# Residual kept by image columns, gates in 64x64 tiles, results copied out on VectorE, and a seventh centring bank

**Trace summary.** One profiled execution on the slowest core, in us unless ns is written; L12 is line 12 of the kernel. 1 busy time (PEld: TensorE's weight loads), 2 busy tenths in 40 slices (PEclk: granted clock), 3 DMA queues, 4 the chain that ended last, 5 costly groups with the idle time before them and its releaser, 6 DMA issues.

```text
span 355.7 us, 15764 instructions
## 1 busy us (share of the span) xinstructions
PE 322.4 (91%) x6970; PEld 208.1 (59%) x6970; DVE 261.9 (74%) x439; ACT 236.2 (66%) x445; POOL 131.5 (37%) x118
## 2 busy tenths in 40 slices
PE   4947889999999999999999999999976999996994
PEld 3733436766767676767667677677544344432563
DVE  0863258978978888788889898888567499998262
ACT  2336457667766685776677677767528699896393
POOL 2004254664456446544654664564124000000000
PEclk9986699999999999999999999999998799998999
DMA  8500000000000000000000000000000000000023
GB/s 223 193 0 2 0 5 5 4 4 4 4 5 5 4 5 4 6 2 6 5 4 5 4 4 4 6 4 4 4 3 2 0 1 0 0 2 0 29 89 118
DMA packets 9106, 6.77 MB, mean 19 GB/s; under 512 B 464, under 2 KB 8784, under 8 KB 9040
## 3 DMA queue, kind: packets, MB, share of 16 engines
q1 hardware_dynamic: 8768, 5.65, 5.2%
q10 hardware_dynamic: 272, 0.13, 0.1%
HBM read 3.68 MB, written 2.10 MB: 16 GB/s over the span
## 4 chain that ended last, share of the span: by engine, by line
PE 74%; DVE 13%; ACT 7%; issue 4%; DMA 1%; POOL 0%; SPq 0%; DVEq 0%
PE st_both L756 16%; DVE rden L595 9%; PE num_den L835 6%; PE bank L856 5%; PE num_den L846 5%; PE bank L866 5%; PE bank L936 4%; PE st_both L769 4%; PE bank L821 3%; PE bank L814 3%; PE s_both L708 3%; PE st_both L925 3%; PE s_both L740 2%; PE s_both L880 2%; PE s_both L944 2%
## 5 line engine op out<-in xcount | busy, mean ns | idle before, releaser
L300 POOL TENSOR_TENSOR arena<-kT,mat 128x512 bf16<-128x512 f32 x64 | 65.3, 1041 | 112.8 <-ACT kT L369 112.8
L350 ACT ACTIVATE arena<-st_both 128x1024 f32<-128x1024 f32 x64 | 65.6, 1024 | 60.5 <-PE st_both L769 60.1
L588 DVE TENSOR_REDUCE neg_max<-s_both 128x16 bf16<-128x1024 f32 x64 | 78.4, 1224 | 30.4 <-PE s_both L740 29.8
L756 PE MATMUL st_both<-arena,kT 32*64 32x256 f32 x1024 | 73.0, 395 | 3.1 <-ACT arena L350 2.5
L595 DVE RECIPROCAL rden<-num_den 128x128 f32<-128x128 f32 x64 | 60.8, 953 | 16.0 <-PE num_den L846 14.8
L304 POOL TENSOR_TENSOR arena<-qT,mat 128x1024 f32<-128x1024 f32 x32 | 60.6, 1894 | 0.0
L835 PE MATMUL num_den<-arena 128*32 128x64 f32 x2048 | 41.8, 221 | 3.6 <-issue 1.3
L756 PEld LDWEIGHTS st_both<-arena,kT 32*64 32x64 f32 x1024 | 33.0, 132 | 14.1 <-ACT arena L350 3.6
L846 PE MATMUL num_den<-arena,mat 128*32 128x128 f32 x1024 | 40.5, 276 | 0.2
L835 PEld LDWEIGHTS num_den<-arena 128*32 128x32 f32 x2048 | 34.4, 110 | 8.1 <-DVE rden L595 6.3
L369 ACT ACTIVATE kT<-bank,vec 64x256 f32<-64x256 f32 x64 | 30.1, 470 | 4.4 <-PE bank L857 2.8
(11 more groups left out here) (119 smaller groups left out, 500.2 us busy)
## 6 DMA issues: line engine op xcount, KB each, us to landing
gate<-x SPq DMA_DIRECT2D x8, 256.0 KB, 4.9
out<-o_sb SPq DMA_DIRECT2D x7, 256.0 KB, 2.3
mat<-mats SPq DMA_DIRECT2D x1, 739.0 KB, 6.0
th_raw<-bmats SPq DMA_DIRECT2D x1, 672.0 KB, 6.7
mat<-mats SPq DMA_DIRECT2D x1, 128.0 KB, 2.2
out<-o_sb SPq DMA_DIRECT2D x1, 128.0 KB, 1.9
out<-o_sb ACTq DMA_DIRECT2D x1, 128.0 KB, 2.3
vec<-vecs SPq DMA_DIRECT2D x1, 5.0 KB, 5.5
```

The costliest lines, as they stand in the source:

```text
L300: nc.gpsimd.tensor_tensor(kbd_v[l][:, :, half], by_head(kT[l])[:, :, half], head_only[:, :, half], ALU.mult).then_inc(k_bd[l], 1)
L350: act.activation(P_row[:, v], st_both[:], ACT.Exp).then_inc(exp_done[l], 1)
L588: nc.vector.tensor_reduce(neg_max[:, :, v * 2 * QH:(v + 1) * 2 * QH], s_both[:].rearrange("p s (c k) -> p s c k", k=WTOK), AX.X, ALU.max, ...
L756: mm(st_win[rows_of[i // 2], i % 2, par], kT[l][quad[i], at_w], qbd_v[l][quad[i], :, at_w], start=par == 0, stop=False)
```

**Old kernel.**

| What | Value |
|---|---|
| Time, median of three runs (range) | 356.57 us (355.04 to 358.34) |
| The profiled execution's own time; its span | 358.53 us; 355.7 us |
| Busy: TensorE, VectorE, ScalarE, GpSimd | 322.4, 261.9, 236.2, 131.5 us |
| First gate product begins (L925) | 276.28 us |
| Input product on VectorE, 128x512 (L649) | 673 ns, 8 times |
| Silu of the input gate (L425) | 688 to 702 ns, 8 times |
| Residual copied by columns on ScalarE (L436) | 733 ns, 8 times |
| Result copied out on ScalarE (L472) | 598 ns, 8 times |
| Residual add, 128x144 (L576) | 308 ns |

**Task.**

```python
x = x + L0(gn(x))        # two rounds of windowed attention (8x8 windows, 8 heads), the second one shifted
x = x + L1(gn(x))        # the gated scan:

inp  = silu(x @ Wi + bi); gate = silu(x @ Wg + bg)
lam  = sigmoid(x @ Wl + bl)
inp  = (1 - lam) * inp
hiddens = bidir(inp, lam, 0) + bidir(inp, lam, 1)      # h = lam*h + inp, both ways, along images' axis and rows
feat = (hiddens - mean) * rsqrt(var + 1e-5) * gamma + beta       # over the 64 channels
out  = feat * gate @ Wo + bo
```

**Patch.**

`x2` is laid out by column pair, image and row instead of by image, column pair and row. The projection's transposes read it directly, and the copy `x2_cols` with its bias goes; the output bias is now a constant of 128x128 that is added when the result is copied out. That copy moves from ScalarE to VectorE. The forget and input gates are computed in four 64x64 products; those of the input gate put their output in the other half of the partitions, and ScalarE's silu of it, now two instructions of 64 partitions, crosses it back. Column 6 is centred in bank 2 instead of bank 4, and the projection's output moves from bank 2 to bank 4.

```diff
-        gate_ps, hc_ps = [b[:] for b in bank[0:4]], [bank[i][:] for i in (4, 5, 6, 7, 0, 1, 4, 5)]
-        out_ps, var_ps = gate_ps[2], gate_ps[3]
+        gate_ps, hc_ps = [b[:] for b in bank[0:4]], [bank[i][:] for i in (4, 5, 6, 7, 0, 1, 2, 5)]
+        out_ps, var_ps = hc_ps[0], gate_ps[3]
...
-        x2_v = x2[:].rearrange("p (g i e r) -> p g i r e", g=2, i=PAIRS, r=SIDE)
-        x2_by_col = x2[:].rearrange("p (b k r) -> p b k r", k=COLS, r=SIDE)
-        x2_img = x2[:].rearrange("p (b t) -> p b t", t=HALF_TOK)
+        x2_v = x2[:].rearrange("p (e g i r) -> p g i r e", g=2, i=PAIRS, r=SIDE)
+        x2_img = x2[:].rearrange("p (k b r) -> p b k r", b=IMAGES, r=SIDE)
+        xn2_img = xn2.rearrange("p (k b r) -> p b k r", b=IMAGES, r=SIDE)
...
             def residual(step, slot):
                 act.wait_ge(xt_done, step + 1)
-                act.activation(x2_img.rearrange("p (g i) t -> p g i t", g=2)[:, :, bass.ds(step * 2, 2), :],
-                               bank[slot][:].rearrange("p (g i t) -> p g i t", g=2, i=2), ACT.Copy).then_inc(res_in, 1)
+                to = x2[:].rearrange("p (k g j) -> p g k j", k=COLS, g=2)[:, :, :, step * 2 * SIDE:(step + 1) * 2 * SIDE]
+                for g in range(2):
+                    act.activation(to[:, g], bank[slot][:, g * TOK:(g + 1) * TOK].rearrange("p (k j) -> p k j", k=COLS),
+                                   ACT.Copy).then_inc(res_in, 1)
...
             for b in xn2_act_images:
-                cs = slice(b * HALF_TOK, (b + 1) * HALF_TOK)
-                act.activation(xn2[:, cs], x2[:, cs], ACT.Identity, bias=shift2[:, b:b + 1],
+                act.activation(xn2_img[:, b], x2_img[:, b], ACT.Identity, bias=shift2[:, b:b + 1],
                                scale=rstd2[:, b:b + 1]).then_inc(xn2_act, 1)
...
-                act.activation(raw[k % SLOTS], gate_ps[(3 * k + 1) % 4], ACT.Silu, bias=V["bi"]).then_inc(lig_sb, 1)
+                act.activation(raw[k % SLOTS][0:64, :], gate_ps[(3 * k + 1) % 4][64:128, :], ACT.Silu,
+                               bias=V["bi"][0:64, :])
+                act.activation(raw[k % SLOTS][64:128, :], gate_ps[(3 * k + 1) % 4][0:64, :], ACT.Silu,
+                               bias=V["bi"][64:128, :]).then_inc(lig_sb, 1)
...
-            def residual_by_col(k):
-                act.activation(by_image(x2_cols[:, k * CTOK:(k + 1) * CTOK]), x2_by_col[:, :, k], ACT.Identity,
-                               bias=V["bout"]).then_inc(x2_cols_done, 1)
...
-            def results(k):
-                act.wait_ge(out_done, k + 1)
-                wait(act, stored[k % 2], DMA_INC * (k // 2))
-                act.activation(o_sb[k % 2][:], out_ps, ACT.Copy).then_inc(o_done, 1)
...
+            def results(k):
+                dve.wait_ge(out_done, k + 1)
+                wait(dve, stored[k % 2], DMA_INC * (k // 2))
+                nc.vector.tensor_tensor(o_sb[k % 2][:].rearrange("p (j c) -> p j c", j=BLOCKS),
+                                        out_ps.rearrange("p (j c) -> p j c", j=BLOCKS),
+                                        M["bout_rows"][:, None, :].broadcast_to([128, BLOCKS, 128]),
+                                        ALU.add).then_inc(o_done, 1)
...
             for k in range(1, COLS):
                 gated(k)
+                if k >= 2:
+                    results(k - 2)
+            results(COLS - 2)
+            results(COLS - 1)
...
             def gates(k):
-                for j, w in enumerate(("wl", "wi", "wg")):
-                    n = 3 * k + j
-                    wait(pe, lig_sb, n - 3)
-                    mm(by_image(gate_ps[n % 4]), M[w], xn2_by_col[:, :, k], start=True, stop=True).then_inc(lig_done, 1)
+                wait(pe, lig_sb, 3 * k - 2)
+                for rows, to_i in zip(rows_of, other_rows):
+                    mm(gate_ps[3 * k % 4][rows, :], M["wl"][rows, rows], xn2_col(k)[rows, :], start=True, stop=True)
+                    last = mm(gate_ps[(3 * k + 1) % 4][to_i, :], M["wi"][rows, rows], xn2_col(k)[rows, :],
+                              start=True, stop=True)
+                last.then_inc(lig_done, 2)
+                wait(pe, lig_sb, 3 * k - 1)
+                mm(gate_ps[(3 * k + 2) % 4], M["wg"], xn2_col(k), start=True, stop=True).then_inc(lig_done, 1)
 
             def centred(k):
-                if 4 <= k < 6:
+                if 4 <= k < 7:
                     wait(pe, lig_sb, 3 * COLS - 8 + k + 1)
-                elif k >= 6:
-                    wait(pe, normed_done, k - 5)
+                elif k == 7:
+                    wait(pe, normed_done, 2)
...
-                wait(pe, x2_cols_done, k + 1)
...
-                    mm(out_ps[:, cs], x2_cols[:, at], M["ident"], start=True, stop=False, is_transpose=True)
+                    mm(out_ps[:, cs], x2[:, at], M["ident"], start=True, stop=False, is_transpose=True)
...
             variance(0)
+            centred(6)
             variance(1)
-            centred(6)
             variance(2)
             project(0)
             centred(7)
```

More of the change, by code:

```diff
@@ L52 @@
         ("wg", 128), ("wout", 128), ("head_rows", QH), ("den_cols", 2 * 32), ("of_pair", 2),
-        ("group_half", 64), ("group_both", 128), ("center", 128), ("mean", 128))
+        ("group_half", 64), ("group_both", 128), ("center", 128), ("mean", 128), ("bout_rows", 128))
 BMATS = (("ident_b", WTOK), ("shift_rows", NWIN * WTOK), ("region", NWIN * WTOK), ("other_region", NWIN * WTOK),
@@ L106, in conv_preact_kernel @@
         SCANS = 2 * IMAGES * LEN_R + 2 * SIDE * LEN_B
-        ARENA = SLOTS * SCANS + 2 * IMAGES * HALF_TOK
+        ARENA = SLOTS * SCANS + IMAGES * HALF_TOK
         FIRST = slice(0, PAIRS - 1)
@@ L127, in conv_preact_kernel @@
         fwd_b, bwd_b = ([part(SIDE * LEN_B) for _ in range(SLOTS)] for _ in range(2))
-        x2_cols = part(IMAGES * HALF_TOK)
         xn = {l: sb(f"xn{l}", [128, TOK]) for l in LAYERS}
@@ L178, in conv_preact_kernel @@
         stat2_done = sem("stat2_done")
-        biased, xn2_done, xn2_act, xn2_pool, x2_cols_done = (
-            sem(n) for n in ("biased", "xn2_done", "xn2_act", "xn2_pool", "x2_cols_done"))
+        biased, xn2_done, xn2_act, xn2_pool = (sem(n) for n in ("biased", "xn2_done", "xn2_act", "xn2_pool"))
         lig_done, lig_sb, lamr_sb, lamb_sb, inp_done, inpb_sb, scan_done = (
@@ L310, in _ @@
             for b in xn2_pool_images:
-                cs = slice(b * HALF_TOK, (b + 1) * HALF_TOK)
-                nc.gpsimd.tensor_scalar(xn2[:, cs], x2[:, cs], rstd2[:, b:b + 1], shift2[:, b:b + 1],
+                nc.gpsimd.tensor_scalar(xn2_img[:, b], x2_img[:, b], rstd2[:, b:b + 1], shift2[:, b:b + 1],
                                         ALU.mult, ALU.add).then_inc(xn2_pool, 1)
@@ L447, in _ @@
             gates_in(1)
-            act.wait_ge(y_out[2], PAIRS * 4)
             for k in range(2, COLS):
@@ L451, in _ @@
                 inputs_by_row(k - 1)
-                residual_by_col(k - 2)
             act.preload_act_table_set("natural_log_exp_and_others")
@@ L475, in _ @@
             squares(1)
-            for k in range(COLS - 2, COLS):
-                residual_by_col(k)
-            for t in range(1, COLS + 3):
+            for t in range(1, COLS + 1):
                 if 1 <= t <= COLS:
@@ L484, in _ @@
                     reciprocals(t - 1)
-                if t >= 3:
-                    results(t - 3)
             act.wait_ge(o_done, COLS)
@@ L506, in windows_in @@
                                       bank[2 + slot][:].rearrange("p (i t) -> p i t", i=2)).then_inc(win_in, 1)
-                dve.wait_ge(res_in, step + 1)
+                dve.wait_ge(res_in, 2 * step + 2)
                 for g in range(2):
@@ L510, in windows_in @@
                         b = step * 2 + i + g * PAIRS
-                        last = nc.vector.bn_stats(stats[:, bass.ds(b, 1), :], x2_img[:, bass.ds(b, 1), :])
+                        last = nc.vector.bn_stats(stats[:, b], x2_img[:, b])
                 last.then_inc(stat_done, 1)
@@ L550, in xn2_images @@
                 for b in images:
-                    cs = slice(b * HALF_TOK, (b + 1) * HALF_TOK)
-                    nc.vector.tensor_scalar(xn2[:, cs], x2[:, cs], rstd2[:, b:b + 1], shift2[:, b:b + 1],
+                    nc.vector.tensor_scalar(xn2_img[:, b], x2_img[:, b], rstd2[:, b:b + 1], shift2[:, b:b + 1],
                                             ALU.mult, ALU.add).then_inc(xn2_done, 1)
@@ L578, in add_residual @@
                 for g in range(2):
-                    nc.vector.bn_stats(stats[:, bass.ds(n + g * PAIRS, 1), :],
-                                       x2_img[:, bass.ds(n + g * PAIRS, 1), :]).then_inc(stat2_done, 1)
+                    nc.vector.bn_stats(stats[:, n + g * PAIRS], x2_img[:, n + g * PAIRS]).then_inc(stat2_done, 1)
             by_half_unit = lambda t: t[:].rearrange("p (v q) -> p v q", v=2)
@@ L694, in _ @@
                 if step >= 2:
-                    pe.wait_ge(res_in, step - 1)
```

(19 more changed lines are left out.)

**Estimate beforehand.** TensorE was taken to pace the first half of the last 80 us, with VectorE taking over after the change. The sum was 356.6 - 4.5 + 3.5, about 355.6 us, between 351.5 and 359.5.

**Effect.** Change in run time: +0.93%.

The changed kernel takes 362.04 us (median of 20 runs, 358.34 to 364.64); the kernel before takes 357.96 us over 20 runs beside it. The ratio of the times is 1.0093, with a 95% interval of 1.0068 to 1.0118: slower by 0.9%, some 3.3 us. The profiled execution has a span of 360.1 us, 4.4 us more than that of before.

A forecast was written before the change was run, and what follows sets the result against it.

The forecast's parts named there:

- The tail loses 3.5 us: After the last centring: result copy on VectorE waits behind two operations, 3.1 us a column against 2.4; five columns lose 3.5 us.
- TensorE sets the pace in the first half of the stage, and a column costs 6.0 us: First half of the last 80 us: three gate and four centring products on TensorE, 2.57 + 3.43 = 6.0 us a column.
- Four 64x64 tiles take the time of one product, 0.86 us: Forget and input gates on TensorE: four tiles save 0.86 us a column, 6.0 to 5.15 us; VectorE then paces at 5.3.
- ScalarE swaps a 0.7 us column copy for a 0.7 us silu: ScalarE in the gates: one 0.7 us column copy goes and a second 0.7 us silu comes, per column.
- The scans end 2 to 3 us earlier and the last centring starts 4 us earlier: Gates, scans and centring: scans end 2 to 3 us earlier, and the last centring starts about 4 us earlier.
- The seventh bank fills TensorE's gap: Centring of column 6 can start before the first normalised column, filling TensorE's gap there; no separate size given.
- The rival with 361 us: Residual's 2 KB strides slow VectorE in sixteen attention rounds, and the tail loses clock in new gaps: 361 us; slower, 0.18.

**Why the prediction was wrong.**

The main cause of the slowdown is the result copy on VectorE, placed behind the gated products of a later column while the projection has one output bank. It lengthens the tail by 5.2 us, from 16.58 to 21.75 us. (The tail runs from variance 3, TensorE's variance product of column 3 of columns 0 to 7, to the start of the last result copy.) Three runs show it. With the copy back on ScalarE (and the output bias left out) the tail fell from 21.75 to 16.94 us, and the kernel took 0.9924 of the time before; with the copy alone moved in the kernel before, its tail grew from 16.58 to 21.58 us and its time to 1.0168; and with nothing but the order on VectorE swapped, copy first, the tail was 17.14 us and the time 0.9943. The last of these shows that it is the order, and not the 0.69 us of work.

The prediction gave 355.6 us, 351.5 to 359.5; the measured median was 362.04. Some 1.4 us of this gap are the base: the three runs that the prediction knew had a median of 356.57, and 20 runs gave 357.96. It forecast a gain of 4.5 us ahead of the tail and a loss of 3.5 us in it. The profiles show a gain of 2.1 us, from the first gate product to variance 3 (59.50 to 57.39 us), and a loss of 5.2 us. About 1 us of the gap stays without a place. Its steps, one by one:

- *The tail loses 3.5 us.* The mechanism was right: the copy behind two operations of 0.75 us that wait for the exponential, and a cycle of two columns. So was its period, forecast as 3.1 us a column (its five terms add up to 6.3 us for two columns, where it wrote 6.2) and measured as 3.17 between copies, against 2.4 before. The term that was too small is the sum over columns. It counted only the longer period. But the first copy in the cycle was itself late, 4.31 us after variance 3 began, where it had been 2.64 us. From this copy to the sixth (of column 5) the loss is 12.66 - 9.43 = 3.2 us, the late first copy adds 1.7 and the last two copies 0.3: 5.2 us.
- *TensorE sets the pace in the first half of the stage, and a column costs 6.0 us.* This step failed. VectorE's scans along the images, which begin once a column, stood 5.27 us apart between most columns already before the change; in the middle two gaps were longer, 5.61 and 5.98 us. The 6.0 us were TensorE's load for one column's gates and centring (6.01 measured), but it had run three columns of gates ahead, and VectorE's scans set most of the pace. So a cheaper product could save about 1 us in the middle, and not 0.7 us in each of eight columns.
- *Four 64x64 tiles take the time of one product, 0.86 us.* This was too cheap: 1.02 us passed until the next product began, and TensorE's load fell to 5.51 us a column and not to 5.15. With the silu in two in both kernels, the tiles gave back 2.2 us against full products, 1 of it ahead of the first scan of column 0 along the images.
- *ScalarE swaps a 0.7 us column copy for a 0.7 us silu.* This step failed as well, and it turned the gates' part into a loss. The column copies began only with the third column, while VectorE waits for ScalarE in the first two, where the second silu is pure addition. A silu of 64 partitions takes 0.69 us, as one of 128 does, and in the changed kernel it starts 0.70 us behind its neighbour where full activations follow at 0.57. With full gate products, a second silu made the stretch up to variance 3 longer by 3.8 us (55.77 to 59.55), some 3.2 of them its own by an estimate from another run, whose gates also began at the lower clock. Together the tiles and the two silus cost 1.6 us by the traces (57.39 against 55.77), about 1.0 us by estimate without the clock's part. With both undone, the kernel took 1.0002 of the time before (0.9958 to 1.0046); this kernel had the late copy still, and a tail of 21.75 us.
- *The scans end 2 to 3 us earlier and the last centring starts 4 us earlier.* Counted from the first gate product, the last pair of scans began 0.6 us earlier (49.26 against 49.82 us) and the last centring 2.1 us earlier (53.95 against 56.06). The prediction's sum takes 4.5 us for this part, 0.5 more than its working gives.
- *The seventh bank fills TensorE's gap.* This was right. Put into the kernel before alone, it made the stretch up to variance 3 shorter by 1.9 us and the time 0.9953. About 1.7 us of what it saved between variances 0 and 3 was a clock that didn't fall in the gap: there the centring of column 6 and the variance ahead of it took 1.1 and 0.6 us longer before.
- *The rival with 361 us: the column layout slows VectorE in attention, and the tail loses clock.* Its number came close, by other ways. The residual's largest add takes 298 or 299 ns on average before and after, and its statistics 285 ns. The clock in the changed kernel's tail was 1.00. Whether the layout costs anything else ahead of the gates stays open: they began 1.2 us later in the changed kernel's profile, but between 274.08 and 278.25 us in others of the same attention code. In all five profiles with the column layout the clock fell to the lower level in the last part of attention, and in none of the three without; the last part of attention, from the same wait of TensorE to the first gate, took 14.0 to 15.2 us in the five and 12.8 to 13.0 in the three. No run tests the layout alone.

The Trainium skill, "ScalarE: Activation LUTs", section "What ACT_TABLE_LOAD costs", gives an activation's time by its elements in a partition, at one element a cycle in each lane, and says that activations back to back overlap by about 93 ns. The trace agrees on the first (0.69 us for 64 partitions as for 128) and, for full activations, nearly on the second: they start 0.57 us apart and last 0.68. Beside the halves of 64 partitions in the changed kernel there was no overlap, 0.70 us from start to start with 0.69 us each, and there the measurement decides.

**What to carry to other kernels.**

A copy that frees the only buffer of a loop belongs where its engine meets it as soon as it is ready: ahead of work that itself waits, even if that engine looks idle enough. Before a product is made cheaper, look at the intervals between the starts of the engine that consumes it, since the load of a busy engine need not be the pace. Splitting ScalarE's silu by partitions added a second one of the same 0.69 us, and this counted most in the first columns, where no other work had been taken off the engine yet.

**What the runs showed of the hardware.**

Four products of 64x64 on the four quarters of TensorE began within 0.02 us of each other (277.48 to 277.50 us) and ran side by side. At the full clock such a set took 1.02 us until the next product began, where a full product takes 0.86. The Trainium skill, "TensorEngine Tiling (Array Packing)", section "The Solution", has 64x64 tiles as four independent ones, and the trace agrees.

The clock of TensorE answered to gaps differently from run to run. The first gate products ran at the lower level, 1.2 GHz, in all eight profiles: for 3.6 to 4.0 us in the three where it had fallen early (0.50 from 274.0 us in the kernel before, 2.3 us ahead of its gates), and for 5.1 to 5.7 us in the other five (1.00 until 276.5 us in the changed kernel, 1.0 us ahead of its gates). And after the same idle time of 2.00 us ahead of variance 0, the changed kernel kept the full clock, while the kernel with only VectorE's order swapped fell to 0.68 in the window behind it and took 1.69 us longer for one centring. A difference of this size in one profile is thus no evidence on the edit.
